# A rebuilt front of an eight-core recommendation kernel: smaller first groups, a float32 first tile

## The diff under test

The groups become 1, 1, 2, 3, 3, 3 and 3 tiles. Tile 0's layer 2 is one float32 matmul a bank on the unsplit maps and weights; the split weights are used from tile 1 on. The selection matrices come as bytes. W1 is loaded by ScalarE's queue at the start, and W2 by it in five pieces after the first group's gathers. All dummy matmuls go. The first 12 gathers are issued at once (before: 20), the others one or two at a time in the tiles. GpSimd's adds wait for ScalarE's banks alone, no longer for TensorE's banks for VectorE or for VectorE's folds; in the first four tiles GpSimd does one add of three and VectorE the others. The last tile's VectorE banks accumulate into one set of blocks and its fold is rearranged.

```diff
-FIRST_TILES = (2, 2)
-WARM_UP = (19, 6, 6)
+FIRST_TILES = (1, 1, 2)
...
-    GATHERS = {t: 3 for t in range(8)}
+    FIRST_GATHERS = 12
+    GATHERS = {(t, v): 2 if t < 4 and v < 2 else 1 for t in range(8) for v in range(3)}
+
+    def pool_adds(t):
+
+        return 1 if t < 4 else 3
...
-        sel_raw = sb("sel_raw", [JM, CH + 1, JM])
+        sel_raw = sb("sel_raw", [JM, CH + 1, JM], U8)
...
-        IN_TWO = {"pe": {-2: {4: [0], 6: [1], 8: [2]}, -1: {0: ["x0", 3], 1: [4], 2: [5], 3: [6]}},
+        IN_FIRST = {"pe": {-1: {5: [0, 1], 6: [2, 3], 7: [4, 5], 8: ["x0", 6]}},
+                    "act": {-1: {5: ["maps"]}},
+                    "dve": {-1: {1: [0, 1, 2], 2: ["x0", "maps"]}}}
+        IN_ONE = {"pe": {-1: {3: [0], 4: [1], 5: [2], 6: [3], 7: [4, 5], 8: ["x0", 6]}},
+                  "act": {-1: {5: ["maps"]}},
+                  "dve": {-1: {0: [0], 1: [1, 2], 2: ["x0", "maps"]}}}
+        IN_TWO = {"pe": {-2: {4: [0], 6: [1], 8: [2], 9: [3]}, -1: {0: ["x0"], 1: [4], 2: [5], 3: [6]}},
                   "act": {-1: {3: ["maps"]}},
-                  "dve": {-2: {0: [0], 1: [1]}, -1: {0: [2], 1: ["x0", "maps"]}}}
+                  "dve": {-2: {0: [0], 1: [1], 2: [2]}, -1: {1: ["x0", "maps"]}}}
...
-        IN_THREE = {"pe": {-3: {5: [0], 8: [1]}, -2: {2: [2], 5: [3], 8: [4]}, -1: {0: ["x0"], 1: [5], 3: [6]}},
+        IN_THREE = {"pe": {-3: {2: [0], 4: [1], 7: [2]}, -2: {2: [3], 4: [4], 7: [5]}, -1: {0: ["x0"], 2: [6]}},
                     "act": {-1: {3: ["maps"]}},
-                    "dve": {-3: {0: [0]}, -2: {0: [1], 2: [2]}, -1: {1: ["x0", "maps"]}}}
-        PLANS = {1: IN_TWO, 2: IN_LATE}
+                    "dve": {-4: {2: [0]}, -3: {2: [1]}, -2: {2: [2]}, -1: {1: ["x0", "maps"]}}}
+        PLANS = {1: IN_FIRST, 2: IN_ONE, 3: IN_TWO}
...
@@ sync
-            sp.dma_start(w1_parts[:, :, :, :], a["w1"]).then_inc(w1_in, 16)
...
-            sp.wait_ge(gathered[0], 16 * gathers[0])
-            for q in range(8):
-                w2_load(q)
             for g in range(1, NGR):
...
-                if g == 1:
-                    for q in range(8, NQ):
-                        w2_load(q)
@@ gpsimd
+            def add_last(t):
+
+                pool.wait_ge(act_scaled, NA * t + 3)
+                pool.tensor_tensor(scaled[:, t % 2, 4:8, :], scaled[:, t % 2, 4:8, :],
+                                   scaled[:, t % 2, 8:12, :], ALU.add).then_inc(pool_added, 1)
+
-            done = sum(gathers) - sum(GATHERS.values())
+            done = FIRST_GATHERS
             gather(0, done)
             for t in range(NT):
                 for v in range(NV):
 
-                    pool.wait_ge(y_for_dve, NV * t + v + 1)
-                    if v < 2 and t:
-                        pool.wait_ge(fold_step, FOLDS * (t - 1) + 1 + v)
+                    if v < 2 and t and pool_adds(t - 1) == 3:
                         add_bank(t - 1, v + 1)
                     elif v == 2 and t < NT - 1:
-                        if t:
-                            pool.wait_ge(folded, t)
                         add_bank(t, 0)
-                    if v < GATHERS.get(t, 0):
-                        gather(done, done + 1)
-                        done += 1
+                    if GATHERS.get((t, v), 0):
+                        pool.wait_ge(y_for_dve, NV * t + v + 1)
+                    gather(done, done + GATHERS.get((t, v), 0))
+                    done += GATHERS.get((t, v), 0)
+            add_last(NT - 1)
@@ tensor
-            def warm_up(times):
...
                 if t == 0:
+                    pe.wait_ge(w2_in[q // 2], 16)
+                if t == 1:
                     pe.wait_ge(w2_split, q + 1)
...
-                pe.matmul(dst, low, w2_high[:, cols], start=True, stop=False)
-                pe.matmul(dst, high, w2_low[:, cols], start=False, stop=False)
-                mm = pe.matmul(dst, high, w2_high[:, cols], start=False, stop=True)
+                if t == 0:
+                    mm = pe.matmul(dst, x1_full[:, 0, 0:P], w2_raw[:, cols], start=True, stop=True)
+                else:
+                    pe.matmul(dst, low, w2_high[:, cols], start=True, stop=False)
+                    pe.matmul(dst, high, w2_low[:, cols], start=False, stop=False)
+                    mm = pe.matmul(dst, high, w2_high[:, cols], start=False, stop=True)
...
-            pe.wait_ge(sel_rounded, 1)
-            warm_up(WARM_UP[0])
             spread_x0()
             turn_x0(0)
-            warm_up(WARM_UP[1])
             pe.wait_ge(w1_step, 2)
@@ scalar
+            act.dma_start(w1_parts[:, :, :, :], a["w1"]).then_inc(w1_in, 16)
             act.wait_ge(sel_in, 16)
             act.activation(sel[:, :, :], sel_raw[:, :, :], ACT.Copy).then_inc(sel_rounded, 1)
+            act.wait_ge(gathered[0], 16 * gathers[0])
+            for n in range(NQ // 2):
+                cols = slice(2 * BANK * n, min(2 * BANK * (n + 1), M * S))
+                act.dma_start(w2_raw[:, cols], a["w2"][:, cols]).then_inc(w2_in[n], 16)
             act.wait_ge(spread, 1)
             act.activation(near[:, 0, 0:used[0]], y_bank[0:JM, 0, 0:used[0]], ACT.Copy).then_inc(near_copied, 1)
-            for q in range(4):
+            for q in range(3):
                 w2_to_high(q)
@@ vector
+                slot = 0 if t == NT - 1 else MB * v
...
             def fold_late(t):
 
-                dve.wait_ge(fold_step, FOLDS * t + 1)
-                add_blocks(t, 0, 3, 3).then_inc(fold_step, 1)
+                dve.wait_ge(fold_step, fold_steps(t) + 1)
+                if pool_adds(t) == 1:
+                    dve.wait_ge(act_scaled, NA * (t + 1))
+                    add_blocks(t, 0, 20, 6).then_inc(fold_step, 1)
+                else:
+                    add_blocks(t, 0, 3, 3).then_inc(fold_step, 1)
...
             def fold_last(t):
 
+                dve.wait_ge(pool_added, pool_steps(t) + 1)
+                dve.wait_ge(dve_read, NV * (t + 1))
+                dve.wait_ge(act_scaled, NA * t + 5)
+                add_blocks(t, 0, 12, 8).then_inc(fold_step, 1)
                 dve.wait_ge(act_scaled, NA * (t + 1))
-                for n, (first, other, wide) in enumerate([(12, 20, 8), (0, 12, 6), (0, 3, 3), (0, 18, 2), (0, 2, 1), (0, 1, 1)]):
-                    dve.wait_ge(fold_step, FOLDS * t + 1 + n)
-                    add_blocks(t, first, other, wide).then_inc(fold_step, 1)
+                for n, (other, wide) in enumerate([(20, 8), (4, 4), (2, 2), (1, 1)]):
+                    dve.wait_ge(fold_step, fold_steps(t) + 1 + n)
+                    add_blocks(t, 0, other, wide).then_inc(fold_step, 1)
...
```

More of the change, by code:

```diff
@@ L22 @@
 U32 = mybir.dt.uint32
+U8 = mybir.dt.uint8
 ALU = mybir.AluOpType
@@ L76, in build, with pool_steps, fold_adds, fold_steps @@
     assert NQ == 2 * RING and S == P and BANK % used[0] == 0
-    GATHERS = {t: 3 for t in range(8)}
+    FIRST_GATHERS = 12
+    GATHERS = {(t, v): 2 if t < 4 and v < 2 else 1 for t in range(8) for v in range(3)}
+    def pool_adds(t):
+        return 1 if t < 4 else 3
+    def pool_steps(t):
+        return sum(pool_adds(n) for n in range(t))
+    def fold_adds(t):
+        return 7 if pool_adds(t) == 1 else 6
+    def fold_steps(t):
+        return sum(fold_adds(n) for n in range(t))
     def fields(q):
@@ L152, in build @@
         near_copied = sem("near_copied")
-        w2_in = [sem(f"w2_in{q}") for q in range(NQ)]
+        w2_in = [sem(f"w2_in{n}") for n in range(NQ // 2)]
         mask_in = sem("mask_in")
@@ L221, in form_pairs @@
             return engine.tensor_tensor(out, far, base, ALU.mult)
-        IN_TWO = {"pe": {-2: {4: [0], 6: [1], 8: [2]}, -1: {0: ["x0", 3], 1: [4], 2: [5], 3: [6]}},
-                  "act": {-1: {3: ["maps"]}},
-                  "dve": {-2: {0: [0], 1: [1]}, -1: {0: [2], 1: ["x0", "maps"]}}}
-        IN_LATE = {"pe": {-2: {1: [0], 4: [1], 7: [2], 9: [3]}, -1: {0: ["x0"], 1: [4], 2: [5], 3: [6]}},
-                   "act": {-1: {3: ["maps"]}},
-                   "dve": {-3: {2: [0]}, -2: {0: [1], 1: [2]}, -1: {1: ["x0", "maps"]}}}
-        IN_THREE = {"pe": {-3: {5: [0], 8: [1]}, -2: {2: [2], 5: [3], 8: [4]}, -1: {0: ["x0"], 1: [5], 3: [6]}},
+        IN_FIRST = {"pe": {-1: {5: [0, 1], 6: [2, 3], 7: [4, 5], 8: ["x0", 6]}},
[5 more added lines that the diff above has]
+        IN_TWO = {"pe": {-2: {4: [0], 6: [1], 8: [2], 9: [3]}, -1: {0: ["x0"], 1: [4], 2: [5], 3: [6]}},
+                  "act": {-1: {3: ["maps"]}},
+                  "dve": {-2: {0: [0], 1: [1], 2: [2]}, -1: {1: ["x0", "maps"]}}}
+        IN_THREE = {"pe": {-3: {2: [0], 4: [1], 7: [2]}, -2: {2: [3], 4: [4], 7: [5]}, -1: {0: ["x0"], 2: [6]}},
                     "act": {-1: {3: ["maps"]}},
-                    "dve": {-3: {0: [0]}, -2: {0: [1], 2: [2]}, -1: {1: ["x0", "maps"]}}}
-        PLANS = {1: IN_TWO, 2: IN_LATE}
-        FOLDS = 6
+                    "dve": {-4: {2: [0]}, -3: {2: [1]}, -2: {2: [2]}, -1: {1: ["x0", "maps"]}}}
+        PLANS = {1: IN_FIRST, 2: IN_ONE, 3: IN_TWO}
```

(103 more changed lines are left out.)

## The computation

```python
e = jnp.stack([tbl_0[ids[:, 0]], ..., tbl_38[ids[:, 38]]], axis=1)   # (1024, 39, 16)
def _cin_layer(x0, xk, W, b):
    out = jnp.einsum('bhd,bmd,shm->bsd', xk, x0, W) + b[None, :, None]
    return jax.nn.relu(out)
x1 = _cin_layer(x0, x0, W1, b1)      # W1 (128, 39, 39), x0 = e
x2 = _cin_layer(x0, x1, W2, b2)      # W2 (128, 128, 39)
z = jnp.concatenate([x1.sum(axis=-1), x2.sum(axis=-1)], axis=-1)
h = jnp.concatenate([z, dense_ctx], axis=1)
h = jnp.maximum(h @ W_top1 + b_top1, 0.0)
h = jnp.maximum(h @ W_top2 + b_top2, 0.0)
y = h @ W_top3
```

## Where the time went without the edit

| | before |
|---|---|
| time, median of 3 runs | 215.18 us (213.69 to 217.84) |
| profiled execution: time / span of its slowest core (core 3) | 213.81 / 212.0 us |
| spans of cores 0 to 7 | 200.6, 204.9, 204.7, 212.0, 202.3, 200.9, 204.5, 202.8 us |
| busy share PE / DVE / ACT / POOL | 81% / 66% / 62% / 54% |
| chain that ended last, by engine | PE 38%, issue 28%, DVE 17%, DMA 7%, ACT 4% |

### One profiled run, no edit

How to read it: one execution, slowest core, us unless ns; L and a number is a source line. 1 busy time by engine, 2 the same in 40 slices (tenths; PEclk the granted TensorE clock), 3 DMA queues, 4 the chain that set the end, 5 groups by cost and what they waited for, 6 DMA issues and landing times.

```text
span 212.0 us, 2630 instructions; the slowest of 8 cores (200.6 to 212.0 us)
## 1 busy us (share of the span) xinstructions
PE 171.8 (81%) x703; PEld 129.7 (61%) x703; DVE 140.4 (66%) x359; ACT 131.2 (62%) x462; POOL 113.5 (54%) x94
## 2 busy tenths in 40 slices
PE   0773009759869999579999599999799999999776
PEld 0562007447647778357778377777477787777564
DVE  0220026468496867586877968859999779889941
ACT  2113000787692759826879847779697799999111
POOL 4777730025676876947887976424433436456000
PEclk9999555999996999969999969999999999999958
DMA  5659392470000029930157000570000000000000
GB/s 125 149 141 262 106 165 53 94 167 6 3 3 1 2 30 183 200 90 3 18 113 164 2 3 14 108 163 2 3 0 2 0 0 0 5 0 0 0 2 0
DMA packets 11549, 12.61 MB, mean 59 GB/s; under 512 B 2970, under 2 KB 9876, under 8 KB 11534
## 3 DMA queue, kind: packets, MB, share of 16 engines
q1 hardware_dynamic: 10126, 12.11, 25.5%
q0 software_dynamic: 1408, 0.34, 2.2%
HBM read 11.87 MB, written 0.57 MB: 59 GB/s over the span
## 4 chain that ended last, share of the span: by engine, by line
PE 38%; issue 28%; DVE 17%; DMA 7%; ACT 4%; SPq 3%; POOL 2%; POOLq 0%; DVEq 0%
PE x_bank L377 10%; DVE scaled L536 8%; PE y_bank L401 7%; PE y_bank L402 7%; PE y_bank L403 6%; DVE scaled L528 6%; DMA near<-circle 4%; PE y_bank L354 3%; DVE pairs L221 3%; DMA sel_raw<-in_sel 2%; POOL scaled L316 2%; ACT scaled L470 2%; PE y_bank L451 1%; SPq L285 1%; SPq L284 1%
## 5 line engine op out<-in xcount | busy, mean ns | idle before, releaser
L470 ACT ACTIVATE scaled<-y_bank,x 128x128 f32<-128x128 f32 x432 | 117.4, 427 | 34.7 <-PE y_bank L403 33.9
L316 POOL TENSOR_TENSOR scaled<-scaled 128x512 f32<-128x512 f32 x45 | 57.9, 1286 | 53.0 <-DVE x L569 18.7
L401 PE MATMUL y_bank<-w_high,x_low 128*128 128x512 f32 (+1 forms) x160 | 74.9, 468 | 1.5 <-DVE x_low L579 1.5
L304 POOL DMA_INDIRECT emb<-in_table,idx x44 | 55.1, 1253 | 26.5 <-PE y_bank L403 17.0
L528 DVE SCALAR_TENSOR_TENSOR scaled<-y_bank,x,scaled 128x128 f32<-128x128 f32 x192 | 53.8, 342 | 23.1 <-PE y_bank L403 19.5
L402 PE MATMUL y_bank<-w_low,x_high 128*128 128x512 f32 (+1 forms) x160 | 64.4, 402 | 0.0
L403 PE MATMUL y_bank<-w_high,x_high 128*128 128x512 f32 (+1 forms) x160 | 63.9, 399 | 0.0
L536 DVE TENSOR_TENSOR scaled<-scaled 128x768 f32<-128x768 f32 (+3 forms) x97 | 51.4, 530 | 6.6 <-POOL scaled L316 4.4
L377 PE MATMUL x_bank<-pairs,w_parts 117*128 117x384 f32 (+3 forms) x84 | 34.0, 503 | 26.3 <-issue 13.8
L401 PEld LDWEIGHTS y_bank<-w_high,x_low 128*128 128x128 f32 x160 | 31.0, 194 | 12.1 <-DVE x_low L579 2.1
L377 PEld LDWEIGHTS x_bank<-pairs,w_parts 117*128 117x128 f32 (+1 forms) x84 | 17.1, 214 | 33.5 <-issue 28.1
(11 more groups left out here) (48 smaller groups left out, 50.4 us busy)
## 6 DMA issues: line engine op xcount, KB each, us to landing
pairs<-circle SPq DMA_DIRECT2D x8, 409.5 KB
w_raw<-in_w SPq DMA_DIRECT2D x9, 256.0 KB
pairs<-circle SPq DMA_DIRECT2D x4, 351.0 KB
wt<-in_W_top SPq DMA_DIRECT2D x2, 512.0 KB
w_parts<-in_w SPq DMA_DIRECT2D x1, 819.0 KB
emb<-in_table,idx POOLq DMA_INDIRECT x44, 3.4
near<-circle SPq DMA_DIRECT2D x12, 58.5 KB
pairs<-circle SPq DMA_DIRECT2D x2, 273.0 KB
```

Of the source, the lines that this page charges most:

```text
L304: pool.indirect_dma_start(emb[:, n * D:(n + 1) * D], None, a["table"], bass.IndirectOffsetOnAxis(ap=idx[:, n:n + 1].bitcast(U32), axis=0)) ...
L316: pool.tensor_tensor(scaled[:, t % 2, 12:16, :], scaled[:, t % 2, 12:16, :], scaled[:, t % 2, 16 + 4 * n:20 + 4 * n, :], ALU.add).then_inc ...
L401: pe.matmul(dst, low, w2_high[:, cols], start=True, stop=False)
L470: ins = act.activation(scaled[:, t % 2, MB * n + k, :], y_bank[:, q % RING, k * S:(k + 1) * S], ACT.Copy, scale=x0[:, g % 2, u * M + m:u * ...
```

## On the chip

Slower: a run takes 24.1% more time than it did.

The kernel became slower: 264.15 us (median of 4 runs, 263.14 to 268.9) against 214.44 us, a ratio of 1.241 (95% interval 1.210 to 1.272). The ratio and its interval are taken over undisturbed runs alone, those in which neither half of the chip ran at a visibly lower granted clock than the other, so it is not the quotient of the two medians (1.232). All eight cores are slower: their spans in the profiled execution are 254.1 to 262.9 us, where they were 200.6 to 212.0.

What follows compares the result with a forecast made beforehand. The prediction took a chain before layer 2, not an engine, to bound the kernel around the change. Tile 0 ending near 38 us plus 157 gave a span of 195; with 1.8 us between span and time, 197 us, range 189 to 207.

Steps and rivals of the forecast that it cites:

- the 161 us behind the first tile: After 51 us: loses perhaps 3 of the 6.3 us PE was idle between 51 and 92, and 1 at the end.
- the next groups' pairs: Layer 2's later input: the second group's pairs, half as large, start after six gathers; core 0's VectorE had waited until 34.6 us.
- The front: Up to tile 0's end, slowest core: layer 2 starts near 27 us instead of 39.2, tile 0 ends near 38 instead of 51.
- the idle stretch: VectorE's 16.69 us before the first pairs on the slowest core: survives in part, weights still queued ahead, but ends earlier.
- The float32 matmuls of tile 0: Layer 2 of tile 0: costs 9 to 17 us depending on the clock level, taken as 11.
- The end: Last 14 us of the kernel: 1 us saved through the shorter last sum and without dummies.
- The strongest way to no gain: Front: idle stretch lasts to 30 us, tile 0 takes 17 us at 1.2 GHz, ending at 50; about 212 us; no separate chance.

## Afterwards

### Why the prediction was wrong

The forecast was 197 us and a gain of 8%; the kernel took 264.15 us, where it had taken 214.44, 23% more. The main cause is that GpSimd's adds, freed of their waits, now run while VectorE folds, and hold VectorE's adds up: with these waits put back alone the kernel took 233.27 us.

- **The step that failed: that the 161 us behind the first tile would lose perhaps 3 us, and 1 at the end.** The forecast took these tiles as they were and priced only the front, the stretch up to the end of the first tile. It named the freed adds nowhere, which put their cost at nothing without a reason. From tile 3 to tile 15 (16 tiles, counted from 0) the profiled core took 139.6 us instead of 108.7. With the adds' waits put back alone the kernel took 233.27 us, 31 us less, and that stretch 108.9; with the waits taken away from the kernel before, it rose from 212.76 to 235.75 us (229.81 in its shortest run). So these waits, which looked like lost time for an engine that was idle anyway, kept two engines apart.
- **The mechanism.** VectorE folds the blocks of a tile by adds and then forms the tile's maps in one operation (the map operation, a tensor_scalar). Freed, the three GpSimd adds of a tile run in a row when ScalarE's last banks come, in the middle of VectorE's fold of the tile before. In a late tile three GpSimd adds took 4.32 us, VectorE's four adds 4.66 instead of 1.53 us with them; the map operation took up to 2.05 instead of 0.23 us in other tiles. TensorE's row sum and ScalarE's next tile wait for that map: TensorE waited 25.1 us for it in all, where it had waited 2.0, and ScalarE 21.8, where it had waited 0.3. VectorE's operation that reads PSUM, with one SBUF block beside it, stayed at 341 to 343 ns in all of these kernels. The Trainium skill, page "SBUF — State Buffer", section "Who interferes with whom", says that a VectorE instruction with two SBUF inputs contends with a GpSimd instruction that reads SBUF, that one with at most one SBUF input outside the two-port modes does not, and that the ports they share are an exclusive lock. The trace agrees: VectorE's adds of two SBUF blocks went from 530 to 826 ns (those of 128 columns from 292 to 813), the operation on PSUM did not change. The map operation has one SBUF input and was held up all the same; whether it runs in a two-port mode no run here shows. With GpSimd's adds cut to one column of 128 (the rest left out of the sum), nothing else changed, VectorE's adds were at 531 ns, the map operation at 0.23 us, and the kernel took 222.16 us in one run.
- **A second step that failed: that the next groups' pairs come early enough.** The forecast priced only the second group's pairs, and took back part of the stall that the kernel before had. But the new plan forms the first pairs of the fourth and fifth group in tiles 2 and 3, and issues only 12 gathers instead of 20 at the start, so that those groups' data come later. VectorE takes its work in the order of its program: it stood 6.42 and 7.81 us for a DMA, and TensorE 7.76 and 9.11 us behind it; from tile 0 to tile 3 the profiled core took 55.8 us instead of 34.0. With 20 gathers first, on top of the waits, the kernel went from 233.27 to 221.02 us, and VectorE's wait for pairs from 18.5 to 2.7 us.
- **The front.** Layer 2 was put at 27 us and started at 25.5, in part by luck. The kernel before was measured on its worst core, where VectorE stood 16.69 us ahead of the first pairs and layer 2 began at 39.2 us; on its other seven cores that stretch was 2.4 to 4.0 us and layer 2 began at 22.4 to 28.9. After, all eight cores stood 3.63 us there and began layer 2 at 22.1 to 25.5, so no run shows that the change shortened the idle stretch, and most of the 12 us to be won existed on one core only. The float32 matmuls of tile 0 cost 13.2 us, within the 9 to 17 given, where 11 was taken. Tile 0 was to end near 38 us, but tile 1 began only at 45.1: the second group's layer 1, 3.0 us, lies in its middle, and TensorE stood 3.05 us there for its pairs.
- **The end.** Of the 1 us to be won there, 0.3 came: from the map operation of the last tile but one to the end of the span the profiled core took 14.6 us instead of 14.9.
- **The strongest way to no gain** named ahead of the result (212 us: a long idle stretch and a first tile at the low clock) lay in the front too. A rival that followed the changed waits, which stand in the diff, was missing.
- **What stays open.** With the waits put back and 20 gathers first, the kernel was still 3.4% (1.2 to 5.6%) over before. The time was that of two cores on which TensorE stood 9.8 and 9.6 us in the front; the other six ended between 204.5 and 210.9 us. What held those two was not isolated, and no variant was faster than the kernel before.

### What to carry to other kernels

Before taking a wait away from an engine with time to spare, look at what the other engines do in the time it would move to. Two SBUF inputs on VectorE beside a GpSimd add cost VectorE 0.3 us an add here in the mean, while its operations that read PSUM lost nothing (341 ns): place GpSimd's adds over the latter. Where an engine takes up work at a fixed place in its order, a load that is issued later stops all that stands behind that place.

### What the runs showed of the hardware

- The map operation, a tensor_scalar of 128 columns with one SBUF input, was held up too: 226 to 229 ns in all 16 tiles before, up to 2,054 ns after, and 226 to 229 ns with the GpSimd adds short.
- The hold goes both ways: with GpSimd's adds cut to one column of 128, they took about 0.2 us as a rule and up to 2.01 us; the one at 176.52 us ended 0.06 us behind the VectorE add of two SBUF blocks that ran until 177.57.
- TensorE's granted clock was lower after the change, by core 0.873 to 0.888 in the mean, than before (0.920 to 0.949), and in between with the adds' waits put back (0.904 to 0.933). In the stretch from 170 to 205 us, of which TensorE was busy 28.6 us, it was 0.85, and 1.00 before in a like stretch (153 to 198 us), of which it was busy 43.7.
- In the spread, rounded matmuls of 128 columns began 0.20 us after one another, those of 256 columns before 0.12 us, both at a granted clock of 1.00 in the profile's windows; the 16 of them took 3.3 us, with half the columns, instead of 2.1. The columns are not shown to be the cause: the weight loads between them, 117x117 in both, took 0.32 us after and 0.18 before. On core 5 of the kernel before, where the granted clock was 0.50 (1.2 GHz), these loads took 0.31 us and matmuls of 256 columns began 0.21 us apart. So by its weight loads TensorE ran at the low level in the front of the changed kernel, although the profile's figure says 1.00; no dummy matmuls came ahead of it there. In tile 0 the loads that began up to 29.94 us took 0.34 us, those from 31.30 us on 0.19.
